# Two kernel halves planned as one list schedule on eight Trainium2 cores

**Trace summary.** The page is one execution under the profiler, slowest core; times in us unless marked ns, Lnnn a source line. Parts: engine busy times, 40 slices in busy tenths (PEclk is TensorE's granted clock), DMA queues, the critical chain, the costliest instruction groups (busy, mean ns, idle before and its releaser), DMA issues.

```text
span 756.0 us, 13349 instructions; the slowest of 8 cores (743.9 to 756.0 us)
## 1 busy us (share of the span) xinstructions
PE 718.7 (95%) x4179; PEld 406.2 (54%) x4179; DVE 563.0 (74%) x1416; ACT 365.2 (48%) x763; POOL 286.2 (38%) x307
## 2 busy tenths in 40 slices
PE   7999999999999999999898999999799999999987
PEld 4454555544445445444777877787443333354554
DVE  2366689999999999710699999998838999834443
ACT  3423535614556657685144343663317217797611
POOL 5221036805776877877323434441310000002020
PEclk9999999999999999999999999999959999999999
DMA  8551160030000000000210000000100000000000
GB/s 239 121 124 23 34 183 17 17 85 16 2 2 1 16 2 17 2 16 1 65 20 1 1 2 0 1 1 1 29 1 2 1 16 2 1 17 23 2 29 7
DMA packets 22302, 21.50 MB, mean 28 GB/s; under 512 B 8634, under 2 KB 16828, under 8 KB 22204
## 3 DMA queue, kind: packets, MB, share of 16 engines
q1 hardware_dynamic: 20988, 18.28, 9.7%
q0 software_dynamic: 768, 1.57, 0.9%
q10 hardware_dynamic: 480, 0.79, 0.5%
HBM read 11.29 MB, written 0.62 MB: 16 GB/s over the span
## 4 chain that ended last, share of the span: by engine, by line
PE 32%; DVE 9%; issue 7%; ACT 3%; POOL 2%; POOLq 0%; ACTq 0%; DVEq 0%
PE rotary_ps_slot L1773 4%; PE rotary_ps_out L1734 4%; PE rotary_ps_slot L1790 4%; PE rotary_ps_scores L1716 3%; PE rotary_ps_slot L1690 3%; PE rotary_ps_scores L1773 3%; DVE rotary_piece_max L2057 2%; DVE rotary_ps_slot L2059 1%; ACT rotary_probs L1824 1%; PE rotary_ps_scores L1790 1%; PE rotary_ps_slot L1782 1%; DVE rotary_h_work L2134 1%; PE rotary_ps_scores L1656 1%; PE rotary_ps_scores L1644 1%; PE rotary_ps_slot L1753 1%
## 5 line engine op out<-in xcount | busy, mean ns | idle before, releaser
L1212 ACT ACTIVATE latent_probs<-latent_ps_scores 128x512 f32<-128x512 f32 (+1 forms) x320 | 148.7, 540 | 121.2 <-PE latent_ps_scores L1072 70.8
L1297 POOL TENSOR_TENSOR latent_both<-latent_probs 128x512 f32<-128x512 f32 (+2 forms) x144 | 158.1, 1118 | 65.7 <-ACT latent_probs L1212 64.9
L1357 DVE TENSOR_REDUCE latent_piece_max<-latent_ps_slot 128x1 f32<-128x512 f32 x192 | 119.6, 681 | 9.2 <-PE latent_ps_slot L1026 8.8
L1026 PE MATMUL latent_ps_slot<-latent_k_stack,latent_q_stack 96*128 96x512 f32 (+3 forms) x320 | 117.2, 414 | 2.6 <-DVE latent_piece_max L1361 1.0
L1072 PE MATMUL latent_ps_scores<-latent_q_stack,latent_k_stack 98*128 98x512 f32 (+1 forms) x320 | 109.3, 397 | 1.1 <-ACT latent_probs L1212 0.7
L1824 ACT ACTIVATE rotary_probs<-rotary_ps_scores 128x512 f32<-128x512 f32 (+3 forms) x160 | 72.1, 549 | 51.7 <-PE rotary_ps_scores L1716 40.8
L1026 PEld LDWEIGHTS latent_ps_slot<-latent_k_stack,latent_q_stack 96*128 96x128 f32 x320 | 56.2, 189 | 49.3 <-DVE latent_piece_max L1357 20.4
L1072 PEld LDWEIGHTS latent_ps_scores<-latent_q_stack,latent_k_stack 98*128 98x128 f32 x320 | 59.6, 191 | 30.6 <-ACT latent_probs L1212 17.7
L1361 DVE CUSTOM_DVE_ANT_0 latent_ps_slot<-latent_ps_slot,future_q 128x128 f32<-128x128 f32 (+3 forms) x128 | 59.6, 516 | 18.6 <-PE latent_ps_slot L1026 18.4
L1096 PE MATMUL latent_ps_out<-latent_probs,latent_v_tiles 128*32 128x512 f32 (+3 forms) x640 | 66.7, 534 | 0.6 <-ACT latent_probs L1212 0.6
L2057 DVE TENSOR_REDUCE rotary_piece_max<-rotary_ps_slot 128x1 f32<-128x512 f32 x96 | 58.8, 680 | 4.3 <-PE rotary_ps_slot L1690 4.3
(11 more groups left out here) (256 smaller groups left out, 1231.2 us busy)
## 6 DMA issues: line engine op xcount, KB each, us to landing
latent_q_stack<-w_gate_up_T_high SPq DMA_DIRECT2D x28, 128.0 KB, 2.4
x_tok<-in_x SPq DMA_DIRECT2D x4, 512.0 KB, 9.7
latent_q_stack<-w_gate_up_T_low SPq DMA_DIRECT2D x14, 128.0 KB, 2.4
latent_inverse_all<-latent_inverse SPq DMA_DIRECT2D x28, 64.0 KB, 2.0
latent_k_stack<-latent_k_part POOLq DMA_DIRECT2D x24, 64.0 KB, 2.0
raw_gu<-in_w_gu SPq DMA_DIRECT2D x1, 1408.0 KB, 8.9
latent_probs<-in_wqT_a SPq DMA_DIRECT2D x1, 1024.0 KB, 9.8
latent_probs<-in_wo_a SPq DMA_DIRECT2D x1, 1024.0 KB, 8.6
```

What stands on the lines that cost most here:

```text
L1026: nc.tensor.matmul(out[:, 0:w], stacks.q[0:MROW, u % att.ring, row * P:(row + 1) * P], stacks.k[0:MROW, g % att.kv_groups, c * CH:c * CH + ...
L1212: nc.scalar.activation(probs[:, s % att.probs_slots, bank, off:], ps_s[number % SCORE_BANKS][:, off:], ACT.Exp, scale=att.scale).then_inc( ...
L1297: nc.gpsimd.tensor_tensor(both[:, a % SUM_BUFFERS, bank, off:], probs[:, 2 * pair % att.probs_slots, bank, off:], probs[:, (2 * pair + 1) ...
L1357: nc.vector.reduce_max(piece_max[:, u, row, c:c + 1], scored, AX_X).then_inc(slot_read, 1)
```

**Timings so far.**

| | us |
|---|---|
| median of 3 runs (slowest core) | 756.8 (755.4, 756.8 and one of 833.2) |
| profiled execution, slowest core (core 0) | 756.0 |
| the fastest core in it (core 3) | 743.9 |
| busy on core 0: PE, DVE, ACT, POOL | 718.7, 563.0, 365.2, 286.2 |
| latent half on core 0 ends with L1233 | 359.6 |

**Reference program.**

```python
x = x + attn_a(layernorm(x))   # 8 heads of 128, keys and values of rank 32 (two groups), causal softmax
x = x + ffn(layernorm(x))      # gate, up, down; every operand passes fp4_quant_dequant in blocks of 16
x = x + attn_b(layernorm(x))   # 16 heads of 16, one key and value head, rotary, biases, causal softmax
x = x + ffn(layernorm(x))      # the same weights again

def ffn(x):                    # H = 256, I = 704
    return fp4_linear(silu(fp4_linear(x, w_gate)) * fp4_linear(x, w_up), w_down)
```

**Modification.** Both halves are put into one `Plan` (`plan_whole`) and one block. There is no barrier; each engine has one queue with instructions of both halves. What the barrier had guarded is now a wait for single jobs: `over` (the last latent values and sums) before the own half's first `normalize`, `blank` and `weights` (their memory is that of the latent half), `room_free` before the first tile's `center` (its buffers lie where the raw weights lay), the latent `divide` of its chunk before each `proj`. The tiles go in the order 0 to 7, 12 to 15, 8 to 11, and attention b takes its chunks in the order 0, 1, 3, 2. There are 3 slots for both halves; the bank of the latent sums becomes a fourth when the last of these sums is kept. The planner now looks 100 ns ahead: of an engine's jobs that can start within that time of the earliest it takes the one with the longest tail. It reckons 155 ns in place of 90 for each change between small and large TensorE tiles.

```diff
-PLACES = (1, 3, 0, 2)
+PLACES = (0, 1, 3, 2)
 LATENT_PLACES = (0, 1, 3, 2)
+TILE_ORDER = [c * CHUNK_TILES + t for c in LATENT_PLACES for t in range(CHUNK_TILES)] + [TILES + u for u in range(CHUNKS)]
+OWN_ORDER = LATENT_PLACES
...
+    def open_banks(self, key):
+        phase = key[0]
+        found = list(range(SLOTS))
+        if phase == "own" and self.placed.get(("latent", "keep_sums")):
+            found.append(SUMS_BANK)
+        if key in self.early and not self.scoring[phase] and (phase == "latent" or self.scores_left["latent"] == 0):
+            found += range(SLOTS, SLOTS + SCORE_BANKS)
+        return found
...
-            begins, rank, at, name, where = min(best.values())
+            chosen = []
+            for found in best.values():
+                soon = min(found)[0] + look
+                chosen.append(min((f for f in found if f[0] <= soon), key=lambda f: (f[1], f[0])))
+            begins, rank, at, name, where = min(chosen)
...
+    over = [("latent", "values", len(LATENT.steps) // 2 - 1), ("latent", "keep_sums", last)]
+    p.job("last", "SP", ("last_gather",), 4000, [("latent", "keep_sums", last)])
...
-    p.job("blank", "POOL", ("blank",), 5000)
+    p.job("blank", "POOL", ("blank",), 5000, over)
...
-        ready = [("last_divide",)] if t // CHUNK_TILES == LATENT.chunk_order[-1] else []
+        place = LATENT.chunk_order.index(t // CHUNK_TILES)
+        ready = [("last_divide",)] if place == CHUNKS - 1 else [("latent", "divide", place * LATENT.groups + LATENT.groups - 1)]
...
+def plan_whole():
+    plan = Plan()
+    latent, added = plan_latent(LATENT, plan)
+    own = plan_own(ROTARY, plan)
+    plan.banks, plan.added = {"latent": latent, "own": own}, added
+    plan.finish = plan.run(plan.banks, ("values", "sums"))
...
+    plan.keep_warm(WARM, 2600.0)
```

More of the change, by code:

```diff
@@ L43 @@
 AHEAD = 1
+SLOTS = 3
+SUMS_BANK = SLOTS + SCORE_BANKS
+PHASES = ("latent", "own")
+LOOK = 100
 EXP_MASK = 0x7F800000
@@ L192, in begin @@
         at, where = 0.0, None
+        if not all(other in self.done for other in self.once[key]):
+            return None
         for other in follows:
@@ L203, in begin @@
             free = []
-            for n in range(self.slots + (self.spare if key in self.early and not self.scoring else 0)):
+            for n in self.open_banks(key):
                 filled = self.filled[n]
@@ L437, in plan_latent, with plan_own @@
                 p.job("divide", "POOL", ("divide", u), 1300, [("spread", u), ("keep", u)], port=True)
-    p.added = added
-    p.banks = banks
-    p.finish = p.run(banks, ("values", "sums"))
-    for n, bank in enumerate(banks):
-        p.open_at[("scores", *bank)] = p.done[("exp", *banks[n - SCORE_BANKS])] + 230 if n >= SCORE_BANKS else p.opened(("scores", *bank))
-    p.keep_warm(WARM, 2600.0)
-    return p
-def plan_own(att):
-    p = Plan(att.slots, SCORE_BANKS)
+    plan.freed_by["latent", "sums_bank"] = plan.last_keep_sums = ("latent", "keep_sums", len(units) - 1)
+    return banks, added
+def plan_own(att, plan):
+    p = Phase(plan, "own")
     units, steps = att.units, att.steps
@@ L649, in build_kernel @@
         weights = RotaryWeights(nc, ctx, stacks, wq_b, wq_rot, wk_b, wk_rot, wv_b, bq, bq_rot, bk, bk_rot, bv, wo_b, bo, cos_t, sin_t)
[L650 to L652 removed]
+        own = own_half(nc, ctx, kept, ROTARY, banks, latent, weights, stacks, probs, out_a, out_b, y_out)
+        halves = {"latent": latent, "own": own}
@@ L1437, in attend_own, with sb, sem @@
-def attend_own(nc, kept, att, weights, stacks, probs, out_a, o_t, y_out):
+    def sb(name, shape, dt=F32, of=held, side="left"):
+        return of.enter_context(nc.sbuf_tensor(f"{att.name}_{name}", shape, dt, side=side))
+    def sem(name):
+        return ctx.enter_context(nc.semaphore(f"{att.name}_{name}"))
+    piece_max = sb("piece_max", [P, len(units), rows, CHUNKS])
+    row_max = [sb(f"row_max{i}", [P, rows]) for i in range(2)]
+    max_part = [[sb(f"max_part{i}{n}", [rows, P], att.dt) for n in range(2)] for i in range(2)]
@@ new lines, in latent_half @@
+    sums_sb = kept["sums"]
+    sums_sq = [sb(f"sums_sq{i}", [P, GH * CH // P]) for i in range(2)]
+    inverse_sq = [sb(f"inverse_sq{i}", [P, GH * CH // P]) for i in range(2)]
+    inverse = sb("inverse_all", [P, CH])
+    inverse_dram = nc.dram_tensor(f"{att.name}_inverse", [len(units), GH, CH], F32).ap()
+    ps_s, ps_o, ps_n = banks.scores, banks.out, banks.sums
+    both = sb("both", [P, SUM_BUFFERS, GH, CH])
+    stats = sb("stats", [P, tiles, 6])
+    moments = sb("moments", [P, 2, tiles, 2])
@@ new lines, in latent_half @@
+    spread = sb("variance_eps", [P, 2, tiles])
+    rstd = sb("rstd", [P, 2, tiles])
+    shift = sb("shift", [P, 2, tiles])
+    xn = o_t[:, 6:8].rearrange("p u (t d) -> p (u t) d", d=D)
+    xn_t = o_t[:, 4:6]
+    q_part = [kept[name][:].rearrange("p c n -> p (c n)")[:, 0:2 * DC * CH].rearrange("p (b m n) -> p b m n", b=2, m=DC) for name in ("w_high", "w_low")]
+    k_part = [sb(f"k_part{i}", [kv_rows, att.buffers, CH], F32R, side="right") for i in range(2)]
+    w_q_raw = probs[:, 2].rearrange("p a (b d) -> p (a b) d", d=D)
@@ L1450, in attend_own @@
-    freed_at = {}
-    for op in order:
-        if op[0] == "from":
-            engine = schedule.jobs[op][0]
-            freed_at[op[1:]] = (engine, 1 + sum(of[0] == engine for of in freed_at.values()))
     place = {c: u for u, (_, c) in enumerate(units)}
@@ new lines, in own_half @@
+    sums_sq = [sb(f"sums_sq{i}", [P, GH * CH // P]) for i in range(2)]
+    inverse_sq = [sb(f"inverse_sq{i}", [P, GH * CH // P]) for i in range(2)]
+    inverse = [sb(f"inverse{i}", [P, CH]) for i in range(2)]
+    inverse_dram = nc.dram_tensor(f"{att.name}_inverse", [len(units), GH, CH], F32).ap()
+    ps_s, ps_o = banks.scores, banks.out
+    stats, moments, spread, rstd, shift = (kept[f"own_{n}"] for n in ("stats", "moments", "spread", "rstd", "shift"))
+    xn, xn_t = sb("xn", [P, tiles, D]), sb("xn_T", [P, DC, CH])
@@ L2206 @@
+    return OwnHalf(sync, tensor, scalar, gpsimd, vector).end(finish)
 def kernel(**inputs):
```

2529 lines of the change are left out of this document (1319 added, 1210 removed).

**Outcome.** Run time went down by 2.3%.

The changed kernel takes **740.4 us** in the median of 4 runs against 757.9 before (4 runs): ratio 0.977, 95% interval 0.975 to 0.980. That is 17.4 us faster, and 3.8 us more than the 736.6 forecast, inside the range. (In one run of each kernel, 754.1 and 833.2, cores of a die ran at a lower clock than in the others; such runs, of which e3, e4, e5 and e8 have two each, count in no ratio, and without them the medians here are 739.9 and 756.8.)

The account below looks back on a forecast made before the run. The latent half was taken as bound by TensorE, with time lost where the halves meet and at the tiles' end. 756.0 - 18.2 - 4 + 2 = 735.8, plus 0.8 to the median: 736.6 us; 8-in-10 range 722 to 754.

Parts of the forecast that it names:

- The filling where the halves meet: From 300 to 560 us, tiles beside the last latent units without a barrier fill TensorE to 98.2%: -18.2 us.
- The sign that I named: TensorE busy for 97% or more in stretches from 300 to 540 us would show the first step.
- The end of the tiles: Around the last tile, other ready units fill TensorE and 9 more piece reads come earlier: -4 us, bounds nothing and -5.4.
- Table loads: 24 loads in place of 8 around the tiles' Silus, nearly all covered by TensorE's work: +2 us.
- Look-ahead: The planner's 100 ns only chooses between jobs starting at nearly the same time: nothing, up to 1 us either way.
- Waits for single jobs: Waits for the last latent values and sums delay attention b's first chunk, but other tiles' work covers it: nothing.
- the 60 that I gave as a danger: Last latent values over 60 us later than 359.6, starving the first chunk's attention b, would make the prediction wrong.
- Rival C: With holes filled, the slowest core also catches up as its clock stays high: 726 us, about 10.6 on top, chance 0.13.
- The sign that I gave for C: No stretch after the last tile's `down` addition may have a clock near 0.62.
- Rivals B and D: B: latent exponentials held up by table loads, 748 us, chance 0.22; D: GpSimd's queue becomes the bound, 771 us, 0.10.

Follow-up runs that it names:

- e3: Changed kernel with every first feed-forward tile held until the last latent values and sums, so no tile runs beside latent units: 748.7 us, ratio 0.989.
- e4: Kernel before with only the planner's two changes, 100 ns look-ahead and 155 ns per change of tile size: 758.9 us, ratio 1.002.
- e5: Kernel before with attention b's chunk order 0, 1, 3, 2 alone, barrier kept: unclear; the two runs that count took 751.5 and 752.9 us.
- e8: Changed kernel with Exp in place of Silu, so no table loads (computes another function): the runs that count took 732.1, 736.1 and 737.1 us.
- e10: e3 (no tile beside latent units) with the warm-ups of e7, against the kernel before: 740.4 us, ratio 0.977.
- e9: Changed kernel with e7's warm-ups and 10 more ahead of TensorE's 2.37 us wait at 525 us: 728.5 us, ratio 0.961.
- e1: Changed kernel with the planner's look-ahead at 0 instead of 100 ns: 746.4 us, ratio 0.986.
- e12: Kernel before with 14 warm-up matmuls ahead of TensorE's 3.1 us wait at 543 us, nothing else: 747.4 us, ratio 0.987.
- e2: Changed kernel with the own half's old orders, tiles 0 to 15 and chunks 1, 3, 0, 2: 746.9 us, ratio 0.986.
- e7: Changed kernel with 8 warm-up matmuls ahead of the wait before the first scores and 6 ahead of unit 4's first scores: 734.9 us, ratio 0.972.
- e11: Changed kernel at 90 ns per tile-size change, 8 warm-ups before the first scores, 14 at the 3.34 us wait at 532: 729.4 us, ratio 0.963.

**Why the prediction came out as it did.**

- **The filling where the halves meet (-18.2).** The mechanism holds: VectorE's hole is gone, and the part from unit 4's sums to the last `down` is 17.2 us shorter. But it was put down to the overlap alone, and for that it is too large: e10 and e9 show 11.9 in time and 9.4 at full clock. The rest hangs at least in part on the planner, whose look-ahead e1 prices at about 15 us at equal clock for the whole program. The sign that I named, TensorE at 97% or more from 300 to 540, did not come: 37.75 + 19.20 + 57.13 + 115.91 = 230.0 of 240 us, 95.8%, where I had put 98.2%. What is missing went mostly into waits for VectorE, which tiles and latent units fill together (58.07 of 60 us from 300 to 360). Ahead of this stands a misread row: of 180 to 300 I wrote that VectorE had half of its time free, but the 59.00 is the weight loads' column, and VectorE's is 114.11 of 120. The sum does not use it, but it hid which engine would be short. The last `down` is 6.9 us earlier, not 18, because 10.3 had been lost ahead of it.
- **The end of the tiles (-4).** Mis-sized. It measured -12.3 on core 0 (219.0 to 206.7). Two things are in it. With its hole filled (e12) core 0 of the kernel before takes 208.7, so about 10 are clock; from there to e9's 202.3 on core 0 are 6.4, and 6.5 of the median hang on the order of chunks and tiles (e2). I counted only 9 piece reads, with 5.4 as the bound, and left the clock behind the last tile out of the sum, though its 0.62 stood in the rows.
- **Table loads (+2).** Right in size: 2 to 4 us (e8), though TensorE was not busy throughout at each Silu.
- **Look-ahead (nothing, up to 1 us either way).** This step failed, in both directions. At equal clock the look-ahead is worth about 15 us (e1). It also makes the early order with the wait of 1.87 us at 61 to 66 us, behind which six of eight cores drop to about half clock. The sum had no term for anything ahead of 300 us, and with the second wait, ahead of unit 4's scores, 10.3 us were lost there on core 0. e7 fills both, and they are back.
- **Waits for single jobs (nothing).** The last latent sums are kept 74.7 us later than before, beyond the 60 that I gave as a danger, and attention b did not starve: TensorE is busy 115.91 of 120 us from 420 to 540.
- **Rival C (726, the slow core catches up).** The price was well placed: the clock behind the last tile cost the kernel before 10.8 us (e12), and I reckoned 10.6. It did not come back, because the new order lost as much elsewhere: 11.9 us (e9 against the changed kernel). With its three large holes filled the changed kernel takes 728.5, near C. The sign that I gave for C, no stretch near 0.62 behind the last `down`, did not come in the changed kernel: 540 to 550 has 0.66 on core 0.
- **Rivals B and D** fell with e8 and the 1317 ns.

That the total is only 3.8 us off is luck: the look-ahead and the tail gained what the sum did not have, the early loss and an overlap smaller than forecast took it back. What stays open: why one core keeps its clock behind the same wait behind which another loses it, how e2's 6.5 us split between the order of chunks and that of tiles (e5 puts about 6 on the chunks, in the kernel before and on two runs), and why the look-ahead is worth so much more in the one program.

**What to carry to other kernels.**

When a planner fixes the order, compare the old and the new program in the part that the change isn't meant to touch, first by marks (a unit's end), then by the granted clock of each core. A stretch with TensorE 100% busy at a clock of 0.5 or 0.6 is a loss that the busy share hides. Look for the longest wait of TensorE ahead of it, and put warm-ups ahead of that wait into a bank that is surely empty, not behind it into the one that is waited for. And a tie break of 100 ns is no detail in a plan of this kind: cost it by a run, not by its size.

**What the runs showed of the hardware.**

Behind single TensorE waits of 1.87, 2.37 and 3.11 us, each in a program that is otherwise about 95% busy, the granted clock was 0.61 (68 to 80 us in the changed kernel), 0.50 (530 to 540 in e7) and 0.50 (550 to 560 in the kernel before), all on core 0. Filling a wait gave more than its length: 10.8 us for the one of 3.11 (e12), 6.4 for the one of 2.37 (e9 against e7), 5.6 for the two early ones of 1.87 and 1.75 (e7). With 6 to 14 matmuls of 128x512 in the wait (0.39 us for one in the profile, 1.03 for four in a row) the clock of the stretches behind it was 1.00 on all eight cores.

On the same program some cores lose it and others don't: in e4 seven of eight, in the changed kernel six, in the kernel before, at 540, all eight to a different depth (clock over 540 to 560 from 0.50 to 0.86). The runs of e9 lie within 0.4 us and those of e12 within 0.8, those of the kernel before within 4 (beside e12) to 8 (beside e1). But e11, filled as well, scatters over 4, so how much of the scatter is this loss is not shown.
